# A fused attention chain of 32 sequences: three written-out first periods, another order of products, and a residual on VectorE

**Trace summary.** How to read it: one execution, slowest core, us unless ns; L and a number is a source line. 1 busy time by engine, 2 the same in 40 slices (tenths; PEclk the granted TensorE clock), 3 DMA queues, 4 the chain that set the end, 5 groups by cost and what they waited for, 6 DMA issues and landing times.

```text
span 880.7 us, 20860 instructions
## 1 busy us (share of the span) xinstructions
PE 845.0 (96%) x7044; PEld 759.9 (86%) x7044; DVE 685.8 (78%) x1546; ACT 573.9 (65%) x1261; POOL 646.0 (73%) x1009
## 2 busy tenths in 40 slices
PE   7779999999999999999999999999999999998985
PEld 4558998999899899999899999989889999897884
DVE  4558877887888788787877877888778788887756
ACT  4526677767667766766677667766776676676541
POOL 9124587777777877777778777877877777777775
PEclk9669999999999999999999999999999999999997
DMA  8413334342333443323334342233343423333001
GB/s 226 87 40 61 65 74 84 74 84 67 67 67 74 79 84 74 78 66 64 77 70 84 73 85 71 64 67 76 76 85 73 84 66 70 66 74 62 16 1 37
DMA packets 57682, 63.64 MB, mean 72 GB/s; under 512 B 8036, under 2 KB 45030, under 8 KB 57575
## 3 DMA queue, kind: packets, MB, share of 16 engines
q1 hardware_dynamic: 56870, 61.51, 33.7%
q10 hardware_dynamic: 704, 0.79, 0.7%
HBM read 15.87 MB, written 8.39 MB: 28 GB/s over the span
## 4 chain that ended last, share of the span: by engine, by line
PE 90%; DVE 3%; DMA 2%; issue 1%; ACT 1%; SPq 1%; POOL 1%; POOLq 0%; ACTq 0%; DVEq 0%
PE X L463 20%; PE X L545 20%; PE X L335 18%; PE S L561 7%; PE X L577 7%; PE S L479 7%; PE X L377 4%; PE S L335 3%; PE S L377 2%; PE X L393 1%; DMA k_stack<-k_hi 1%; SPq L303 1%; PE X L491 1%; PE S L508 1%; DMA q_stack<-maxT_lo 1%
## 5 line engine op out<-in xcount | busy, mean ns | idle before, releaser
L1358 POOL TENSOR_TENSOR a_lo<-act_f,a_hi 128x512 fp32r<-128x512 f32 x124 | 160.3, 1293 | 21.4 <-ACT a_hi L727 17.8
L1004 DVE TENSOR_REDUCE neg_max<-S 128x8 f32<-128x960 f32 x128 | 143.9, 1148 | 38.6 <-PE S L479 38.6
L897 ACT ACTIVATE probs_all<-S 120x512 f32<-120x512 f32 x256 | 138.0, 600 | 38.3 <-PE S L561 34.6
L463 PE MATMUL X<-hT_lo,w_hi 128*128 128x256 f32 x512 | 152.4, 298 | 0.8 <-DVE S L1043 0.8
L545 PE MATMUL X<-w_lo,a_hi 128*128 128x256 f32 x512 | 149.7, 292 | 1.7 <-POOL a_lo L1358 1.6
L545 PE MATMUL X<-w_hi,a_lo 128*128 128x256 f32 x512 | 144.1, 281 | 0.0
L463 PE MATMUL X<-hT_hi,w_hi 128*128 128x256 f32 x512 | 143.9, 281 | 0.0
L545 PE MATMUL X<-w_hi,a_hi 128*128 128x256 f32 x512 | 143.6, 280 | 0.0
L463 PE MATMUL X<-hT_hi,w_lo 128*128 128x256 f32 x512 | 143.4, 280 | 0.0
L733 ACT ACTIVATE late<-X 128x512 f32<-128x512 f32 x128 | 75.8, 592 | 90.0 <-PE X L463 86.5
L1012 DVE SCALAR_TENSOR_TENSOR act_f<-late,X 128x512 f32<-128x512 f32 x128 | 87.1, 681 | 30.6 <-ACT late L733 30.3
(11 more groups left out here) (171 smaller groups left out, 2327.4 us busy)
## 6 DMA issues: line engine op xcount, KB each, us to landing
q_stack<-q_hi SPq DMA_DIRECT2D x62, 256.0 KB, 5.6
xs<-in_x_dram SPq DMA_DIRECT2D x32, 256.0 KB, 2.8
q_stack<-q_lo SPq DMA_DIRECT2D x31, 256.0 KB, 6.9
out_dram<-x_tiles SPq DMA_DIRECT2D x31, 256.0 KB, 2.2
k_stack<-k_hi SPq DMA_DIRECT2D x128, 60.0 KB, 2.5
cs<-in_ctx_dram SPq DMA_DIRECT2D x32, 120.0 KB, 2.2
k_stack<-k_lo SPq DMA_DIRECT2D x64, 60.0 KB, 2.5
act_f<-in_L_xattn_W_dram SPq DMA_DIRECT2D x1, 1024.0 KB, 5.1
```

The source lines that it names most:

```text
L463: last = nc.tensor.matmul(o, (w1_hi, w1_lo)[s][:, c, m * P:(m + 1) * P], (hT_hi, hT_lo)[v][:, c], start=(n == 0), stop=(n == len(parts) - 1))
L897: nc.scalar.activation(probs[:, 2 * p:2 * p + 2], S[0:LK, t_bank(p)].rearrange("k (h q) -> k h q", h=2), ACT.Exp).then_inc(probs_set, 1)
L1004: V.tensor_reduce(neg_max[:, :, t].rearrange("p (a m) -> p m a", a=2)[:, pairs], S[:].rearrange("p b n -> p (b n)").rearrange("p (m n) -> ...
L1358: G.tensor_tensor(a_lo[:, u], act_f[:, u], a_hi[:, u].bitcast(F32), ALU.subtract).then_inc(a_split, 1)
```

**Old kernel.**

| what | value |
|---|---|
| time, median of 3 runs | 882.88 us (882.37 to 884.66) |
| the profiled execution's own time, and its span | 882.51 us, 880.7 us |
| busy share of the span: PE, DVE, ACT, POOL | 96%, 78%, 65%, 73% |
| mean granted TensorE clock, as a share of full | 0.976 |
| 0 to 70 us: PE busy in each 10 us | 3.98, 9.52, 7.45, 6.93, 7.60, 8.49, 8.04 us |
| the same slices: granted clock | 1.00, 1.00, 0.67, 0.82, 0.66, 0.66, 0.66 |
| 450 to 800 us (350 us): busy PE, DVE, ACT, POOL | 349.79, 285.77, 244.19, 274.08 us |
| the same stretch: granted clock | 1.00 |

**Task.**

```python
def _L0_xattn_ref(Q, KV, ...):
    qn = _layer_norm(Q, ln_q_g, ln_q_b)
    q, k, v = heads(qn @ Wq + bq), heads(KV @ Wk + bk), heads(KV @ Wv + bv)
    attn = jax.nn.softmax(jnp.einsum('bhqd,bhkd->bhqk', q, k) / jnp.sqrt(DH), axis=-1)
    ctx = rows(jnp.einsum('bhqk,bhkd->bhqd', attn, v))
    x = Q + (ctx @ Wo + bo)
    h = _layer_norm(x, ln_ff_g, ln_ff_b)
    return x + jax.nn.silu(h @ W1 + b1) @ W2 + b2

def _L1_xattn_ref(query, key, value, gamma, beta):
    Q_phi, K_phi = jax.nn.elu(query), jax.nn.elu(key)
    KV = jnp.einsum('bnd,bne->bde', K_phi, value)
    Z = 1.0 / (jnp.einsum('bnd,bd->bn', Q_phi, K_phi.sum(axis=1)) + 1e-6)
    x = query + jnp.einsum('bnd,bde->bne', Q_phi, KV) * Z[..., None]
    return (x - mean) * jax.lax.rsqrt(var + 1e-5) * gamma + beta
```

**Modification.** The first three periods (f is sequence 0, 1, 2) get an order of their own on TensorE, ScalarE and VectorE. In the second, the scores of a are issued with the second sequence's x columns between them. In the third the four groups of scores come right behind the context columns, VectorE takes all four maxima in a row ahead of x_low and the residual, the key and value copies and k_hi go from ScalarE to VectorE, and the transposed scores run in the order 0, 1, 2, 4, 5, 6, 3, 7. While sequence d does not exist, SyncE issues the rows of the maxima ahead of the copies of the keys instead of behind them. In the later periods, the columns of q_phi go between the two halves of the first feed-forward block, the key and value projection comes ahead of the mixing product, and the linear attention comes behind the k columns and half a feed-forward block; the mixing product is written to S bank 2 instead of the shared X bank 1. The residual is one fused VectorE instruction for each of the two tiles, behind the division; ScalarE's scaling and GpSimd's addition go away.

```diff
...
+        def in_period(n, f):
+            return f is not None and number(f) == n
...
-                if f is not None:
+                early = d is None
+                if f is not None and not early:
                     copy_keys()
                 if a is not None:
...
                     copy_queries()
+                if f is not None and early:
+                    copy_keys()
...
+            def mixing(e, b):
 
                 pe.wait_ge(qpT_split, done(e))
                 pe.wait_ge(kp_split, done(e))
-                split_mm(X[0:LK, 1, LQ:2 * LQ], lambda c, s: (kp_hi, kp_lo)[s][:, c],
+                if b is not None:
+                    pe.wait_ge(probs_set, done(b, PAIRS))
+                else:
+                    pe.wait_ge(x3_set, number(e))
+                split_mm(S[0:LK, 2, 0:LQ], lambda c, s: (kp_hi, kp_lo)[s][:, c],
                          lambda c, m: (qpT_hi, qpT_lo)[m][:, c], KD).then_inc(mix_ps, 1)
...
-                    pe.wait_ge(mixed, done(e))
+                    pe.wait_ge(x3_set, done(e))
                 if t > 0:
                     pe.wait_ge(max_set, done(a, 2 * QT, 2 * (t - 1) + half + 1))
...
+                    pe.wait_ge(k_split, done(a))
+                if number(f) == 2:
+                    pe.wait_ge(att_set, 1)
                 if e is not None:
-                    pe.wait_ge(mix_split, done(e))
+                    pe.wait_ge(qpT_split, done(e))
...
+                if in_period(1, f):
+                    context_columns(f, a, d, e)
+                    project_kv(f, a, b)
+                    k_columns(f, a, e)
+                    pe.wait_ge(w1_set, 1)
+                    scores(a, b, e, 0, 0)
+                    scores(a, b, e, 0, 1)
+                    scores(a, b, e, 1, 0)
+                    x_columns(f)
+                    scores(a, b, e, 1, 1)
+                    max_columns(a)
+                    project_q(f)
+                    spread_bo(f, 0)
+                    spread_bo(f, 1)
+                    for p in range(PAIRS):
+                        scores_T(a, b, p)
+                    for G in range(H // 4):
+                        attend(a, d, f, G)
+                    return
+                if in_period(2, f):
+                    context_columns(f, a, d, e)
+                    scores(a, b, e, 0, 0)
+                    scores(a, b, e, 0, 1)
+                    x_columns(f)
+                    scores(a, b, e, 1, 0)
+                    scores(a, b, e, 1, 1)
+                    project_o(b, f, e)
+                    max_columns(a)
+                    project_kv(f, a, b)
+                    project_q(f)
+                    for p in (0, 1, 2):
+                        scores_T(a, b, p)
+                    hidden_columns(b, a)
+                    k_columns(f, a, e)
+                    for p in (4, 5, 6, 3):
+                        scores_T(a, b, p)
+                    scores_T(a, b, 7, freed=7)
+                    for G, after in ((0, 2), (2, 5), (1, 7), (3, 8)):
+                        attend(a, d, f, G, after)
+                    return
...
-                    mixing(e)
+                    mixing(e, b)
                 elif f is not None:
+                    up(0, [0])
                     if e is not None:
                         q_phi_columns(e, a)
-                    up(0)
-                    if e is not None:
-                        mixing(e)
+                    up(0, [1])
                     project_kv(f, a, b)
                     if e is not None:
-                        linear_attention(e, b)
+                        mixing(e, b)
                     k_columns(f, a, e)
                     up(1, [0])
-                if a is not None:
-                    if is_first(a):
-                        pe.wait_ge(w1_set, 1)
+                    if e is not None:
+                        linear_attention(e, b)
+                if a is not None:
                     scores(a, b, e, 0, 0)
...
-                def mixed_scaled():
-
-                    act.wait_ge(z_inved, done(e))
-                    wait(act, y_set, number(e))
-                    for t in range(QT):
-                        last = nc.scalar.activation(x3[:, t], S[:, 2 + t, 0:D], ACT.Identity, scale=z_inv[:, t:t + 1])
-                    last.then_inc(mixed, 1)
...
+                if in_period(1, f):
+                    context_high()
+                    normalise_x()
+                    key_value_rows()
+                    w1_high()
+                    key_high()
+                    keys_exp()
+                    x_high()
+                    maxima_high()
+                    query_high()
+                    act.wait_ge(dense_set, 1)
+                    for p in range(PAIRS):
+                        exponential(p, p)
+                    return
+                if in_period(2, f):
+                    context_high()
+                    normalise_x()
+                    keys_exp()
+                    attended_high()
+                    x_high()
+                    maxima_high()
+                    normalise_hidden()
+                    wait(act, pv_ps, 2 * number(a))
+                    for n, p in enumerate((0, 1, 2, 4, 5, 6, 3, 7)):
+                        exponential(n, p)
+                        if n == 2:
+                            hidden_columns_high()
+                            query_high()
+                    return
...
+                if f is not None:
+                    keys_exp()
                 if e is not None and not is_last(d):
-                    mixed_scaled()
-                if f is not None and not is_first(f) and e is None:
+                    gate(0)
+                if f is not None:
+                    key_value_rows()
+                if is_last(d):
+                    gate(2)
+                if e is not None:
+                    mixed_high()
+                if b is not None:
+                    attended_high()
+                if e is None:
+                    gate(0)
+                if f is not None:
+                    key_high()
+                if f is not None and e is None:
                     normalise_x()
-                if f is not None and b is None:
-                    keys_exp()
-                if a is not None and is_first(a):
-                    w2_high()
                 if not is_last(d):
                     gate(1)
                 hidden_hi(0)
...
+            def residual_out(e):
 
                 dve.wait_ge(la_ps, done(e, QT))
                 V.tensor_scalar(z_den[:], S[:, 2:4, D], Z_EPS, None, ALU.add).then_inc(z_set, 1)
                 dve.wait_ge(z_set, done(e))
-                wait(dve, mixed, number(e))
                 V.reciprocal(z_inv[:], z_den[:]).then_inc(z_inved, 1)
-
-            def residual_out(e):
-
                 dve.wait_ge(z_inved, done(e))
                 wait(dve, y_set, number(e))
                 for t in range(QT):
...
+                if in_period(2, f):
+                    attention_rows(b, 0)
+                    attention_rows(b, 1)
+                    context_low()
+                    denominators(b)
+                    attention_out(b)
+                    keys_elu()
+                    for t in range(QT):
+                        maxima(a, t, 0)
+                        maxima(a, t, 1)
+                    x_low()
+                    residual_in()
+                    maxima_low()
+                    mean_variance(1, stat2, mv2, b)
+                    dve.wait_ge(kv_rows_ps, done(f))
+                    dve.wait_ge(k_ps, number(f))
+                    V.tensor_copy(k_rows[:], X[0:LK, 3, 0:D]).then_inc(k_copied, 1)
+                    dve.wait_ge(pv_ps, 2 * (number(f) - 1))
+                    for i in range(2):
...
+                    query_low()
+                    dve.wait_ge(k_ps, done(f))
+                    dve.wait_ge(k_stacked, 16 * K_DMAS * number(f))
+                    for c in range(KD):
+                        V.tensor_scalar(k_hi[:, c], X[:, k_bank(f), c * LK:(c + 1) * LK], cols[:, 1, c:c + 1], None,
+                                        ALU.add).then_inc(k_hid, 1)
+                    key_low()
+                    x_stats()
+                    mean_variance(0, stat1, mv1, g)
+                    return
...
                 if is_last(d):
                     hidden(d, 2)
                     last_hidden_lo(d, 0)
+                if d is not None and not is_last(d):
+                    hidden(d, 0)
                 if e is not None:
                     dve.wait_ge(mix_hid, done(e))
-                    lo_part(mix_lo[:], X[0:LK, 1, LQ:2 * LQ], mix_hi[:]).then_inc(mix_split, 1)
-                if f is not None and b is not None:
+                    lo_part(mix_lo[:], S[0:LK, 2, 0:LQ], mix_hi[:]).then_inc(mix_split, 1)
+                if f is not None:
                     keys_elu()
                 if is_last(d):
                     hidden(d, 3)
```

(201 more changed lines are left out.)

186 lines of the change are left out of this document (53 added, 133 removed).

**Effect.** New time over old: 1.0173, so slower.

The changed kernel takes 898.41 us (median of 4 runs, 897.88 to 898.85) beside 883.11 us for the kernel before, measured with it: a ratio of 1.0173, 95% interval 1.0157 to 1.0189. It is slower by 15.3 us. The profiled execution took 898.52 us with a span of 896.5 us.

The account below looks back on a forecast made before the run. TensorE was taken to bound the steady periods (349.79 of 350 us busy), waits and the lower clock the first 70 us. The terms summed as 882.9 - 5 (start) + 1 (steady periods), about 879 us, range 867 to 888.

Parts of the forecast that it names:

- The step that sized the steady periods: Steady periods: covered weight loads against new waits, about +0.05 us for each of 28 periods, say +1 us, uncertain in sign.
- two covered waits: TensorE's weight loads in a steady period: waits of 0.24 us for q_phi and 0.19 us for qpT_lo covered, about -0.35 us.
- a wait ahead of the linear attention: Steady period: mix_lo stands behind hidden(0), 0.68 us, on VectorE, so TensorE waits an estimated 0.3 us before the linear attention.
- at most +0.1 us for the residual: Steady period: fused residual, near 0.84 us for two tiles, has one score group less ahead of it; up to 0.1 us more.
- The step on the start: First periods: maxima rows issued first save about 1.5 us, maxima in a row 3.5 us; sum -5 us.
- The forecast's yardstick: Third period: transposed scores resume at 67.42 us; with maxima in a row they should start some 7 us earlier, counted as 3.5 us.
- The forecast's own way to a slower time: Two new waits of 0.3 and 0.25 us every period, start gains only 2 us: about 887 us; slower overall had 0.23.

**Why the prediction was wrong.**

The forecast was 879 us, a start 5 us faster and steady periods about equal; the kernel takes 898.41 us instead of 883.11 us. The loss has three parts of like size. With the written-out start alone the kernel took 887.50 us, 4.6 us over the kernel before (ratio 1.0052, 1.0037 to 1.0067). With the new order of the products added to that, and the residual still on ScalarE and GpSimd, it took 892.38 us, about 5 us more. With the residual on VectorE as well, which is the whole change, it takes 898.41 us, 6 us more. Each ratio is against the kernel before on the run's own chip, and by the intervals the two last differences are good to about 2 us.

**The main cause is the residual and the order together.** A steady period grew from 25.35 to 25.68 us, and there are 27 of them behind the fifth start, 9.0 us. In the new order the fused residual, 0.88 us, stands on VectorE between the end of the linear attention and the first maximum, in a chain without idle time (division, residual, two maxima, a product of the feed-forward gate, the keys' low part, the sum behind the output projection and its statistics, two maxima) at whose end TensorE waits 0.32 us in each period. With the residual put back on ScalarE and GpSimd and nothing else changed, that wait went and the period fell to 25.46 us. With the fused residual put into the kernel before, the period was 25.39 us and the kernel took 884.41 us: there VectorE had stood idle 1.15 us for the scores at this place, and the residual fitted in. TensorE's idle time says the same: from 400 to 700 us it was 0.17 us before, 3.61 us in the changed kernel, 1.97 us with the residual put back, and 0.21 us with the fused residual in the old order.

**The step that sized the steady periods failed in one term.** The forecast had -0.35 us for two covered waits, +0.3 us for a wait ahead of the linear attention, and at most +0.1 us for the residual.
- The covered waits came true: the loads of q_phi and of the mixing product no longer wait.
- The wait ahead of the linear attention did not come: the low part of the mixing product ended at 414.77 us, and the linear attention began at 414.83 us, right behind the half block before it.
- The residual was mis-sized: its place in the new order cost 0.22 us a period, and the order without it 0.11 us. The forecast looked only at the scores that need its PSUM bank, and there too little: TensorE's load waited 0.42 us, not 0.1. What fell away between the linear attention and the second scores is not one group of scores, as the forecast had it, but the k columns and half a block; one group of scores and half a block are left. It left out VectorE's chain behind the residual. The order has a share that does not need the fused residual: with the scaling on ScalarE the load of the second scores still waited 0.37 us. That the 0.11 us a period that stay are this wait is read from the trace; no run took it away alone.

The Trainium skill says in Perfetto Trace Analysis, under Optimizing Scalar/DVE Operations, that work may be moved to ScalarE or GpSimd when VectorE is saturated. Here VectorE was not, with 289.48 of 350 us busy in the steady part, and moving the residual back still gained 6 us: what counted was its place in the chain.

**The step on the start failed in sign.** The forecast counted 5 us of gain, 1.5 us in the second period from the rows of the maxima copied first and 3.5 us in the third from maxima taken in a row; with the start alone the kernel lost 4.6 us. The forecast followed the maxima and the transposed scores and left out the copies that the scores of the next period need.
- In the second period TensorE no longer waits 2.99 us for the rows of the maxima, but the row of bo now stands ahead of the transposed scores. The third period began at 46.9 us in the profile of the start alone and at 49.6 us in that of the whole change, instead of 47.3 us.
- In the third period 10.7 us lie between the first scores and the transposed scores instead of 13.0 us, so that up to 2.3 us of the 3.5 us are there, at a higher granted clock. The forecast's yardstick, 67.42 us, was where the transposed scores go on; they had started at 65.67 us. The scores themselves came 1.8 us later in the period, and the part behind the transposed scores took 3.2 us more, so that the period grew from 24.5 to 27.2 us.
- The copies: in the second period those of the queries and of the keys stand behind a load that waits for x_bo (the rows plus the output bias) on GpSimd, and x_bo waits for the row of bo, which TensorE now makes only behind the query projection. SyncE stood 7.7 us at that load, the keys landed at 56.73 us, and TensorE had waited 6.95 us. In the third period the key projection moved behind the output projection, so that keys and queries become ready together at its end, and nine copies follow.

With the second period's keys issued ahead of that load, the wait in the third period was still 5.4 us, now for the queries, and the kernel took 897.21 us, 1.2 us less than the changed kernel and within the intervals. With the third period's keys ahead of the queries as well it took 900.27 us. So the start is shown to cost 4.6 us, and the late copies are seen as waits in every trace of it; but no run mended them, and how much of the 4.6 us they are stays open. Making the row of bo earlier, or both copies ahead of the load, was not tried.

The forecast's own way to a slower time, two new waits in each period and a small gain at the start, named the right kind of cause and gave 887 us. It fell short because it kept a gain for the start and gave only 0.2 us to a period that grew by 0.33 us.

**What to carry to other kernels.**

An operation moved to another engine is priced by what waits behind it on that engine: write down the chain from the result it needs to the next thing TensorE waits for, and look for idle time in it. The same two instructions cost 0.04 us a period where VectorE stood idle 1.15 us, and 0.22 us where a new order had used that idle time up. In a prologue, follow every copy that the next period needs to its place in its queue, and see what the entries ahead of it wait for.

**What the runs showed of the hardware.**

A short wait of TensorE was followed by half the clock in one execution and by the full clock in another. With the keys ahead of the loads, a wait of 1.85 us, ended at 78.45 us, was followed by a granted clock of 0.51 from 80 to 85 us, the lower of the two levels (1.2 of 2.4 GHz), and 12 products took 2.57 us instead of 1.42 us. With the residual put back as well, which does not act there, TensorE waited 1.92 us at the same place, the granted clock stayed at 1.00, and the 12 products took 1.41 us. The Trainium skill, in TensorE: Matmul & The Clock Gate, Part 1, says that idleness throttles the array to half its clock and activity releases it; the first execution agrees, and in the second the wait left the clock as it was.

The clock of the start also differs between executions. From 40 to 50 us the changed kernel was granted 0.55, and with only the residual put back, which does not act there, 1.00; the third period then began at 46.8 us instead of 49.6 us. Half of the 5.0 us by which the profiled fourth period came late can be this, which is why the size of the start's loss is taken from the timed runs.
